# Four changes around the input stage of a six-product graph kernel: normalising on ScalarE, and the order in which x pieces and weights are loaded

## The edit

The subtraction and multiplication that normalises each of the 8 input pieces goes from VectorE to ScalarE: VectorE makes 1/std and -mean/std (`scale`), and ScalarE applies both, with the ReLU, in one activation for each of four slices (`normalize`). The other three normalised stages stay as they were. The weights and biases, which ScalarE's queue asked for as the first thing in the kernel, are now asked for by the main load queue after block number 12 in the count from 0 (the 13th), and the two small operations that combine them take a place in VectorE's scheduled order. The scheduler's due times change: all steps 10 us later, the x pieces by their first use instead of one in every 4 us, and their normalising 8 us earlier; some estimated costs are changed too.

```diff
@@ -111,23 +111,24 @@
 PARTIAL = {(p, r) for p, r, kind in GROUPS if kind == "n"}
 
 
-NORM = [("stats", "DVE", 1120, "residual"), ("aggregate", "DVE", 630, "stats"), ("deviation", "ACT", 290, "aggregate"),
-        ("normalize", "DVE", 1550, "deviation"), ("high", "ACT", 620, "normalize"), ("low", "DVE", 690, "high")]
+NORM = [("stats", "DVE", 880, "residual"), ("aggregate", "DVE", 400, "stats"), ("deviation", "ACT", 290, "aggregate"),
+        ("normalize", "DVE", 1300, "deviation"), ("high", "ACT", 620, "normalize"), ("low", "DVE", 690, "high")]
 FRONT = [("evacuate", "ANY", 690, None), ("post", "PE", 900, "evacuate")]
 KEEP = [("transpose", "PE", 440, "normalize"), ("keep", "ACT", 620, "transpose"), ("post_kept", "PE", 900, "keep"),
         ("add_kept", "DVE", 1380, "post_kept")]
 BIAS = [("bias", "DVE", 690, "post"), ("residual", "DVE", 690, "bias")]
 FOLLOW = {
-    START: [("stats", "DVE", 1120, None), *NORM[1:]],
+    START: [("stats", "DVE", 880, None), *NORM[1:3], ("scale", "DVE", 320, "deviation"),
+            ("normalize", "ACT", 1540, "scale"), *NORM[4:]],
     0: FRONT + BIAS + NORM,
     1: FRONT + [BIAS[0], ("high", "ACT", 620, "bias"), ("low", "DVE", 690, "high")],
     2: FRONT + BIAS + NORM + KEEP,
     3: [FRONT[0], ("transpose", "PE", 440, "evacuate"), ("high", "ACT", 620, "transpose"),
         ("low", "DVE", 690, "high"), ("post", "PE", 900, "transpose"), ("add", "DVE", 690, "post")],
-    4: FRONT + [("add", "DVE", 690, "post"), ("stats", "DVE", 1120, "add"), *NORM[1:]],
+    4: FRONT + [("add", "DVE", 690, "post"), ("stats", "DVE", 880, "add"), *NORM[1:]],
     5: FRONT + [("divide", "DVE", 1380, "post")],
 }
-QUARTER, LOAD, HIGH, LOW, SAVE, DEGREE, DEGREE_LOAD, LATENCY = 681, 3050, 1920, 2290, 590, 1260, 1525, 150
+QUARTER, LOAD, HIGH, LOW, SAVE, DEGREE, DEGREE_LOAD, LATENCY = 681, 2800, 1920, 2290, 590, 1260, 1400, 150
 SHARED = {"z": {"post", "post_kept"}, "turned": {"transpose"}}
 RELEASE = {"z": {"bias", "add", "divide", "add_kept"}, "turned": {"keep", "low"}}
 DEGREE_FIRST, DEGREE_EVERY = 92, 2.0
@@ -143,7 +144,7 @@
         after[key] = {k for k in before if k}
 
     def step_due(i):
-        return 4 * QUARTER * i * 1.06
+        return 10000 + 4 * QUARTER * i * 1.05
 
     first_use, latest = {}, {}
     for i, (p, _, c, _) in enumerate(STEPS):
@@ -166,6 +167,8 @@
             ("load", l, 0), ("split_high", l - 1, 0) if l else None,
             ("tile", LAST_STEP[l - SPLIT_SLOTS], KT - 1) if l >= SPLIT_SLOTS else None}, when - 5000)
         work(("split_low", l, 0), "DVE", LOW, {("split_high", l, 0)}, when - 2500)
+    work(("small", 0, 0), "DMA", 2000, {("load", 12, 0)}, 0)
+    work(("combine", 0, 0), "DVE", 510, {("small", 0, 0)}, 80000)
     for d in range(TILES * DEGREE_PARTS):
         when = step_due(DEGREE_FIRST + DEGREE_EVERY * d)
         work(("degree_load", d, 0), "DMA", DEGREE_LOAD, {("degree_load", d - 1, 0) if d else None,
@@ -177,10 +180,10 @@
             min(bank_due.get((p, r, "n"), 1e9), step_due(GROUPS[p, r, "n"][-1]) + 15000))
     for n, (p, r) in enumerate(ENDED):
         if p == START:
-            work(("x", r, 0), "DMA", 800, {("x", ENDED[n - 1][1], 0) if n else None}, 4000 * n - 20000)
+            work(("x", r, 0), "DMA", 800, {("x", ENDED[n - 1][1], 0) if n else None}, step_due(first_use[0, r]) - 24000 if n else 0)
         names = [f[0] for f in FOLLOW[p]]
         if p < 5 and (p + 1, r) in first_use:
-            goal = step_due(first_use[p + 1, r])
+            goal = step_due(first_use[p + 1, r]) - (8000 if p == START else 0)
         else:
             goal = step_due(GROUPS[p, r, "m"][-1]) + 12000
         back = {}
@@ -232,7 +235,7 @@
             e, step = engine[key], key[0]
             if any(step in SHARED[what] and held[what] for what in held):
                 continue
-            start = max(free[e], when + (0 if step in ("tile", "load", "x", "degree_load") else LATENCY))
+            start = max(free[e], when + (0 if step in ("tile", "load", "x", "small", "degree_load") else LATENCY))
             rank = (start, -1 if e == "PE" and step != "tile" else due[key])
             if best is None or rank < best[0]:
                 best = rank, key
@@ -299,6 +302,7 @@
         moments = sbuf("moments", [P, 2, KT, 2])
         std = sbuf("std", [P, 2, KT])
         rstd = sbuf("rstd", [P, 2, KT])
+        shift = sbuf("shift", [P, 2, KT])
         degrees = sbuf("degrees", [P, TILES, DEGREE_PARTS])
         inverse = sbuf("inverse", [P, TILES])
 
@@ -332,6 +336,8 @@
         moments_ready = semaphore("moments_ready")
         std_ready = semaphore("std_ready")
         rstd_ready = semaphore("rstd_ready")
+        scaled = semaphore("scaled")
+        x_normalized = semaphore("x_normalized")
         normalized = semaphore("normalized")
         g_high_ready = semaphore("g_high_ready")
         g_ready = semaphore("g_ready")
@@ -441,7 +447,11 @@
                              adj_rows[tile, :, part * DEGREE_COLS:(part + 1) * DEGREE_COLS]).then_inc(
                                  row_loaded[d % DEGREE_SLOTS], 16)
 
-            steps = dict(load=load, x=load_x, degree_load=load_rows)
+            def load_small(_, __):
+                sp.dma_start(w[:], weights).then_inc(small_loaded, 16)
+                sp.dma_start(b[:], biases).then_inc(small_loaded, 16)
+
+            steps = dict(load=load, x=load_x, small=load_small, degree_load=load_rows)
             for _, step, p, r in ORDER["DMA"]:
                 steps[step](p, r)
             for n, (p, r) in enumerate(ENDED[-BLOCKS:]):
@@ -459,8 +469,6 @@
 
         @block.scalar
         def _(act):
-            act.dma_start(w[:], weights).then_inc(small_loaded, 16)
-            act.dma_start(b[:], biases).then_inc(small_loaded, 16)
             act.wait_ge(constants_made, 1)
 
             nc.scalar.activation(std[:, 1, 0:1], eps[:], ACT.Sqrt)
@@ -497,6 +505,14 @@
                 act.wait_ge(moments_ready, PLACE["DVE"]["aggregate", p, r])
                 nc.scalar.activation(std[:, parity(p, r), :], moments[:, parity(p, r), :, 1], ACT.Sqrt,
                                      bias=eps[:]).then_inc(std_ready, 1)
+
+            def normalize(p, r):
+                k = parity(p, r)
+                act.wait_ge(scaled, PLACE["DVE"]["scale", p, r])
+                for s in range(KT):
+                    step = nc.scalar.activation(subs(u[:, k, :])[:, s, :], subs(columns(x, r))[:, s, :], ACT.Relu,
+                                                bias=shift[:, k, s:s + 1], scale=rstd[:, k, s:s + 1])
+                step.then_inc(x_normalized, 1)
 
             def high(p, r):
                 out = columns(g_high[(p + 1) % 2], r)
@@ -507,7 +523,10 @@
                     act.wait_ge(transposed, PLACE["PE"]["transpose", p, r])
                     step = nc.scalar.activation(out, turned[:], ACT.Copy)
                 else:
-                    act.wait_ge(normalized, PLACE["DVE"]["normalize", p, r])
+                    if p == START:
+                        act.wait_ge(x_normalized, PLACE["ACT"]["normalize", p, r])
+                    else:
+                        act.wait_ge(normalized, PLACE["DVE"]["normalize", p, r])
                     step = nc.scalar.activation(out, u[:, parity(p, r), :], ACT.Relu)
                 step.then_inc(g_high_ready, 1)
 
@@ -518,7 +537,7 @@
                 nc.scalar.activation(kept[:], turned[:], ACT.Relu).then_inc(kept_ready, 1)
 
             steps = dict(split_high=split_high, degree=degree, evacuate=evacuate, save=save,
-                         deviation=deviation, high=high, keep=keep)
+                         deviation=deviation, normalize=normalize, high=high, keep=keep)
             for _, step, p, r in ORDER["ACT"]:
                 steps[step](p, r)
 
@@ -526,7 +545,7 @@
         def _(dve):
             nc.vector.memset(eps[:], EPS).then_inc(constants_made, 1)
 
-            def combine_weights():
+            def combine(_, __):
                 dve.wait_ge(small_loaded, 32)
                 nc.vector.tensor_tensor(K0_LESS_K2, K0, K2, ALU.subtract).then_inc(weights_made, 1)
                 dve.wait_ge(weights_made, 1)
@@ -583,13 +602,21 @@
                     step = nc.vector.bn_aggr(moments[:, parity(p, r), s, :], stats[:, parity(p, r), s, :])
                 step.then_inc(moments_ready, 1)
 
+            def scale(p, r):
+                k = parity(p, r)
+                dve.wait_ge(std_ready, PLACE["ACT"]["deviation", p, r])
+                nc.vector.reciprocal(rstd[:, k, :], std[:, k, :]).then_inc(rstd_ready, 1)
+                dve.wait_ge(rstd_ready, PLACE["DVE"]["scale", p, r])
+                nc.vector.scalar_tensor_tensor(shift[:, k, :], moments[:, k, :, 0], -1.0, rstd[:, k, :],
+                                               ALU.mult, ALU.mult).then_inc(scaled, 1)
+
             def normalize(p, r):
                 k = parity(p, r)
                 dve.wait_ge(std_ready, PLACE["ACT"]["deviation", p, r])
```

(10 more changed lines are left out.)

## The program it belongs to

```python
h = jnp.maximum(_layernorm(x, axis=-1), 0.0)
x = x + relu(adj @ (h @ W0) + b0)
h = jnp.maximum(_layernorm(x, axis=-1), 0.0)
h = relu(adj @ (h @ W1) + b1); x = x + relu(adj @ (h @ W2) + b2)
h = jnp.maximum(_layernorm(x, axis=-1), 0.0)
T1 = adj @ h; T2 = 2 * (adj @ T1) - h
x = x + h @ K0 + T1 @ K1 + T2 @ K2 + b3
h = jnp.maximum(_layernorm(x, axis=-1), 0.0)
x = x + (adj @ h) / adj.sum(-1, keepdims=True) @ W3
```

## Baseline

| | before |
|---|---|
| median of 3 (lowest to highest) | 1139.15 us (1137.54 to 1141.23) |
| the profiled execution: its own time; its span | 1136.48 us; 1134.7 us |
| TensorE busy | 1109.1 us, 98% of the span |
| VectorE busy | 732.6 us, 65% |
| ScalarE busy | 665.2 us, 59% |
| one transfer: block of adj; piece of x; weights; biases | 1024 KB; 256 KB; 448 KB; 256 KB |
| granted TensorE clock, mean | 1.000 |

### Profiler output for the unedited kernel

The page is one execution under the profiler, slowest core; times in us unless marked ns, Lnnn a source line. Parts: engine busy times, 40 slices in busy tenths (PEclk is TensorE's granted clock), DMA queues, the critical chain, the costliest instruction groups (busy, mean ns, idle before and its releaser), DMA issues.

```text
span 1134.7 us, 12638 instructions
## 1 busy us (share of the span) xinstructions
PE 1109.1 (98%) x5120; PEld 921.1 (81%) x5120; DVE 732.6 (65%) x847; ACT 665.2 (59%) x638; POOL 0.7 (0%) x6
## 2 busy tenths in 40 slices
PE   4999999999999999999999999999999999999998
PEld 3777888888888888888888888888878888888886
DVE  7999775655665544777666475544547666549985
ACT  5775544443766575676676566666665344437663
POOL 0000000000000000000000000000000000000000
PEclk9999999999999999999999999999999999999999
DMA  9999565654998899878989887889986656548896
GB/s 373 367 369 351 215 226 199 224 219 152 357 392 309 305 333 330 329 265 308 337 315 334 293 331 290 313 319 322 330 296 239 244 193 215 202 170 326 323 358 216
DMA packets 56217, 328.70 MB, mean 290 GB/s; under 512 B 6240, under 2 KB 6240, under 8 KB 24928
## 3 DMA queue, kind: packets, MB, share of 16 engines
q1 hardware_dynamic: 55872, 327.18, 78.6%
q10 hardware_dynamic: 288, 0.72, 0.2%
HBM read 325.78 MB, written 2.10 MB: 289 GB/s over the span
## 4 chain that ended last, share of the span: by engine, by line
PE 84%; DVE 7%; DMA 5%; ACT 2%; issue 1%; SPq 0%; DVEq 0%; ACTq 0%
PE acc L705 26%; PE acc L709 26%; PE acc L706 26%; DVE a_low L537 5%; PE z L672 4%; DMA adj_row<-adj_rows 3%; DMA raw<-adj_blocks 2%; ACT a_high L472 1%; DVE u L594 1%; PE turned L663 1%; PE z L680 1%; ACT adj_row L479 0%; DVE g_low L606 0%; DVE stats L577 0%; ACT y L486 0%
## 5 line engine op out<-in xcount | busy, mean ns | idle before, releaser
L537 DVE TENSOR_TENSOR a_low<-raw,a_high 128x2048 fp32r<-128x2048 f32 x244 | 556.7, 2288 | 294.5 <-ACT a_high L472 294.3
L472 ACT ACTIVATE a_high<-raw 128x2048 fp32r<-128x2048 f32 x244 | 467.1, 1915 | 317.7 <-PE acc L709 273.2
L705 PE MATMUL acc<-a_high,g_high 128*128 128x512 f32 x1536 | 605.2, 394 | 17.6 <-DVE g_low L606 17.6
L709 PE MATMUL acc<-a_low,g_high 128*128 128x512 f32 x1536 | 599.3, 390 | 0.6 <-DVE a_low L537 0.6
L706 PE MATMUL acc<-a_high,g_low 128*128 128x512 f32 x1536 | 598.6, 390 | 0.0
L705 PEld LDWEIGHTS acc<-a_high,g_high 128*128 128x128 f32 x1536 | 289.0, 188 | 75.8 <-DVE g_low L606 18.6
L709 PEld LDWEIGHTS acc<-a_low,g_high 128*128 128x128 f32 x1536 | 288.7, 188 | 63.6 <-DVE a_low L537 3.2
L706 PEld LDWEIGHTS acc<-a_high,g_low 128*128 128x128 f32 x1536 | 289.1, 188 | 57.7
L479 ACT ACTIVATE adj_row<-adj_row 128x1024 f32<-128x1024 f32 x128 | 134.6, 1052 | 59.1 <-DMA adj_row<-adj_rows 58.2
L672 PEld LDWEIGHTS z<-w,y 128*128 128x128 f32 x384 | 49.8, 191 | 6.9 <-ACT y L486 3.2
L672 PE MATMUL z<-w,y 128*128 128x128 f32 x384 | 51.0, 276 | 1.5 <-ACT y L486 1.4
(11 more groups left out here) (30 smaller groups left out, 111.7 us busy)
## 6 DMA issues: line engine op xcount, KB each, us to landing
raw<-adj_blocks SPq DMA_DIRECT2D x244, 1024.0 KB, 6.5
adj_row<-adj_rows SPq DMA_DIRECT2D x128, 512.0 KB, 5.7
x<-x_t SPq DMA_DIRECT2D x8, 256.0 KB, 7.9
out_t<-x SPq DMA_DIRECT2D x8, 256.0 KB, 6.7
w<-weights ACTq DMA_DIRECT2D x1, 448.0 KB, 4.5
b<-biases ACTq DMA_DIRECT2D x1, 256.0 KB, 5.8
```

Source lines behind the costliest of these rows:

```text
L472: nc.scalar.activation(a_high[:, l % SPLIT_SLOTS, :], raw[:, l % RAW_SLOTS, :], ACT.Copy).then_inc(high_split, 1)
L537: nc.vector.tensor_tensor(a_low[:, l % SPLIT_SLOTS, :], raw[:, l % RAW_SLOTS, :], a_high[:, l % SPLIT_SLOTS, :].bitcast(F32), ALU.subtract ...
L705: nc.tensor.matmul(out, g_high[p % 2][:, g_at], high, start=first and k == 0, stop=False)
L709: step = nc.tensor.matmul(out, g_high[p % 2][:, g_at], low, start=False, stop=last and k == KT - 1)
```

## Measured

New time over old: 1.0064, so slower.

The change made the kernel slower: 1146.59 us (median of 6, 1144.91 to 1149.05) against 1139.91 us before (median of 6, 1136.62 to 1141.23), a ratio of 1.0064 with a 95% interval of 1.0044 to 1.0084.

The account below looks back on a forecast made before the run. TensorE, busy for 98% of the span, was taken as the bound. A 2 us earlier start plus 2.6 us of later waits made 4.6 us, counted as 3.9: 1139.15 - 3.9 = 1135.2 us, range 1131.5 to 1139.0 us.

Parts of the forecast that it names:

- The first matmul: Kernel start: with weights, biases and one x piece no longer ahead of block 0, TensorE starts near 13.0 us, gaining 2 us.
- the later 2.6 us of waits: Input stage, mostly 80 to 100 us: with VectorE freed, TensorE's later waits for g_low should go, 2.6 us.
- ScalarE had room: Input stage: ScalarE, busy 14.57 of 20 us, can take the normalising at an estimated 1.5 us a piece.
- The gain of the input stage: First 105 us: of 4.6 us about 3.9 us counted, since the DMA can win back only about 3.2 us and a little.
- The step that failed: From about 105 us on: TensorE itself sets the pace, so what it gains by then is kept to the end.
- The slower end that was named: Input stage: late x pieces and normalising ahead of a_high make TensorE wait two or three times 2 us; about 1143 us.

Follow-up runs that it names:

- before: The kernel without the change, with the old cost estimates and VectorE normalising the input pieces: 1139.91 us (median of 6).
- after: The changed kernel, with normalising on ScalarE, weights asked for later, and new due times and cost estimates: 1146.59 us, ratio 1.0064.

## Afterwards

### Why the prediction was wrong

**What made the kernel slower.** The change rewrote cost estimates that the kernel's scheduler uses: a block transfer of 1024 KB was set to 2800 instead of 3050 ns, a row piece of 512 KB to 1400 instead of 1525 ns, three VectorE operations shorter. They do nothing on the chip, but they gave another order of work from about 280 us on, where ScalarE sums rows of the matrix between its other work. It puts the sums earlier than their rows arrive. ScalarE takes its work in the scheduled order, so the copy that TensorE waits for stands behind a sum whose row is still on its way. In the two traces its waits for rows went from 58.2 to 115.2 us, and the kernel lost 16.0 us between 280 and 683 us; that is more than the change costs on the whole, since the trace of before lies at the low end of that kernel's range. With the input stage of after and the old order of work behind it the kernel took 0.9981 of the time of before instead of 1.0064, so the order behind the input stage costs 0.83%, about 9.5 us. With all old estimates put into the changed kernel it took 0.9975. The two estimates for transfers alone, set into the kernel before, cost 1.37%; against the trace of before it lost 7.3 us ahead of 280 us and 11.3 us from there to 702 us. With rows of half the bytes and after's order unchanged the kernel took 1132.2 us, and the kernel before with the same halved rows 1133.9 us: after gains 1.36% by it and before 0.67%. These runs show the cause; that the estimates fit one stage and not the other is argued: both give 374 GB/s, the input stage moved 378 GB/s over its first 100 us in after, and the stretch from 265 to 450 us moved 319 GB/s in both kernels.

**The steps of the prediction.**

- The first matmul was forecast at 13.0 us instead of 15.01, because fewer bytes stand before the first block, which was to land 2.5 us sooner. In the profiled run of after it came at 12.90, and block 0 was split from 8.02 instead of 10.12 us on. That the number fits is partly luck: in four more traces with the same first requests the first matmul came at 14.23 to 14.41 us, and block 0 was split from 9.34 to 9.52 us on, against 10.12 to 10.31 us in three traces of kernels with the old start. The larger part of the gain thus came in one trace of five. In all five the block was asked for 0.5 us sooner, behind two x pieces instead of three, and without the weights beside it on ScalarE's queue; no run separates these. The Trainium skill says in "DMA: Bandwidth & Descriptors", section "Issuing engines are not separate DMA queues", that transfers started by different engines run on the same 16 DMA engines and interleave. The traces fit this, and no run here shows it by itself.
- VectorE was to be freed, so that the later 2.6 us of waits for the input's second half would go. They went: in the trace of after only the wait at the start is left. ScalarE had room: 1.65 us a piece against 1.5 estimated.
- The gain of the input stage was put at 3.9 us. The two traces show 4.3 us at 280 us, but two other traces with the same order up to there show 3.1 and 1.1 us; the times of the kernel with after's input stage and the old order behind it give 2.2 us (0.1 to 4.3). With halved rows in both kernels no gain could be told from zero. So a gain is there, barely clear of noise, and 3.9 us was probably too much.
- **The step that failed**: "From about 105 us on TensorE itself sets the pace, and what it gains by then is kept to the end." It held until 280 us; between 280 and 683 us TensorE's waits came to 10.9 us against 0.7 us in before, 6.9 us of them in three waits (3.95, 1.85 and 1.05 us) for copies that stood behind late rows on ScalarE, and the lead of 4.3 us became a lag of 11.7 us. The prediction concluded from TensorE's 98% that only its idle time could count, nearly all of it in the first 105 us, and it put the changed estimates at nothing, without a reason. They order the whole kernel. The trace of before had the warning: 58.2 us in which ScalarE waits for rows, and a chain of waits of which 3.4% led through row transfers.
- The slower end that was named, about 1143 us from x pieces that come too late among the blocks, did not happen: in the trace of after TensorE never waited for the input's halves behind the first matmul. The kernel became slower by another way.

### What to carry to other kernels

When orders are made by a scheduler from estimated costs, a changed estimate is a change of every stage that it orders: compare the orders of the two kernels stage by stage before pricing the diff. Where an engine works in order and one of its operations waits for a transfer, the margin is between that transfer and the next thing that somebody else needs from this engine; an estimate that is too short takes that margin without making anything faster. An estimate fitted to the stage with the highest transfer rate should not be used unchecked where the rate is lower. And a gain of 2 us at the start, read from one trace, needs a second one: five traces with the same start differed by 1.5 us there.

### What the runs showed of the hardware

A stall of TensorE of about 4 us cost more than itself. In after it stood for 3.95 us, and the next eight small matmuls took 2.07 us and the ones behind them started 0.43 us apart, before the distance was 0.23 us again; the granted clock of that 30 us stretch is 0.94. At the same place in before it stood for 0.48 us, the eight took 1.16 us, and the clock stayed at 1.00. In the run with after's input stage and the old order behind it TensorE stood there for 2.02 us, the eight took 1.68 us, the next ones again started 0.43 us apart, and the clock of the stretch was 0.94 as well. 512 columns in 0.43 us are 1.2 GHz, the lower of the two levels; the 0.23 us belong to the upper one, 2.4 GHz. The Trainium skill's "TensorE: Matmul & The Clock Gate", section "What's actually happening", describes these two states, the lower one after idling; the trace agrees. Over the stall TensorE's matmuls in after fell back by 5.1 us against those in before, of which 3.5 us are the longer stand; so the lower clock cost about 1.6 us there (6% of 30 us gives 1.8), some two fifths of the stall again.

With halved rows the times scattered less: the kernel before ran from 1136.49 to 1146.02 us in 21 runs, and with halved rows after's order ran from 1131.90 to 1133.13 us in 6 and before's from 1132.03 to 1135.49 us in 4. That the late rows make the scatter is not shown: after, which waits longest for them, ran from 1144.91 to 1149.05 us in 6, and few runs give a narrow range by themselves. What is shown is that a profiled run from the low end of the range hid part of what the rows cost the kernel before: its trace has 3.5 us of waits for `y`, and halving the rows gained about 7.7 us.
